# Graph attention: VectorE and GpSimd share the leaky rule of two steps in every second chunk

**Profile.** One profiled execution on the slowest core, in us unless ns is written; L12 is line 12 of the kernel. 1 busy time (PEld: TensorE's weight loads), 2 busy tenths in 40 slices (PEclk: granted clock), 3 DMA queues, 4 the chain that ended last, 5 costly groups with the idle time before them and its releaser, 6 DMA issues.

```text
span 1138.4 us, 17136 instructions
## 1 busy us (share of the span) xinstructions
PE 1032.0 (91%) x5696; PEld 348.3 (31%) x5760; DVE 835.1 (73%) x1915; ACT 1043.4 (92%) x874; POOL 879.9 (77%) x729
## 2 busy tenths in 40 slices
PE   5688999999999999999999999999999999999874
PEld 3132333333333333333333333323333333333211
DVE  3877778787787787787787877877877877777400
ACT  2088999999999999999999999999999999999994
POOL 6565786977978877978869779788778797686674
PEclk9599999999999999999999999999999999999997
DMA  7792851737634554627516376345556275233000
GB/s 187 201 281 43 202 145 33 185 68 192 161 75 133 103 168 138 173 56 185 152 52 183 68 195 161 57 150 104 160 143 173 56 175 136 66 61 67 7 10 9
DMA packets 216743, 139.81 MB, mean 123 GB/s; under 512 B 197360, under 2 KB 198512, under 8 KB 216656
## 3 DMA queue, kind: packets, MB, share of 16 engines
q1 hardware_dynamic: 214112, 137.44, 48.2%
q10 hardware_dynamic: 2544, 1.29, 0.5%
HBM read 78.28 MB, written 3.07 MB: 71 GB/s over the span
## 4 chain that ended last, share of the span: by engine, by line
PE 38%; issue 19%; ACT 17%; DVE 13%; POOL 11%; ACTq 1%; DMA 1%; DVEq 0%; POOLq 0%
ACT exps L590 13%; PE turn L838 12%; PE scores L935 10%; PE attended L863 10%; DVE masked_out L623 7%; POOL exps L432 6%; PE scores L933 5%; ACT exps L547 3%; DVE masked_out L610 2%; POOL normed L494 2%; POOL mask L425 2%; DVE masked_out L632 2%; DVE shift_rows L668 1%; PE turn L798 1%; POOL rstd L489 1%
## 5 line engine op out<-in xcount | busy, mean ns | idle before, releaser
L432 POOL TENSOR_TENSOR exps<-exps,mask_t 128x1024 f32<-128x1024 f32 (+3 forms) x248 | 518.5, 2093 | 197.4 <-ACT exps L590 190.5
L590 ACT ACTIVATE exps<-scores 128x1024 f32<-128x1024 f32 (+3 forms) x576 | 553.8, 1015 | 45.4 <-PE scores L935 43.7
L547 ACT ACTIVATE exps<-exps 128x2048 f32<-128x2048 f32 (+3 forms) x288 | 543.4, 1887 | 6.2 <-POOL exps L432 1.9
L623 DVE CUSTOM_DVE_ANT_0 masked_out<-turn,mask 128x1024 bf16<-128x1024 f32 (+1 forms) x368 | 449.9, 1223 | 121.0 <-PE turn L838 109.7
L935 PE MATMUL scores<-q_stack,k_stack 108*128 108x512 bf16 (+3 forms) x1152 | 392.4, 376 | 20.2 <-ACT exps L590 11.7
L838 PE MATMUL turn<-k_stack,q_stack 96*128 96x512 bf16 (+1 forms) x1128 | 362.0, 383 | 40.3 <-DVE halves L623 17.7
L863 PE MATMUL attended<-exps,values 128*32 128x512 f32 (+3 forms) x2304 | 303.6, 597 | 2.2 <-ACT exps L547 2.2
L632 DVE CUSTOM_DVE_ANT_0 masked_out<-turn,mask 128x476 bf16<-128x476 f32 (+1 forms) x368 | 239.3, 650 | 51.2 <-PE turn L838 46.4
L933 PE MATMUL scores<-mask_t,eye_b 128*128 128x512 bf16 (+3 forms) x592 | 222.0, 375 | 7.0 <-ACT exps L590 7.0
L838 PEld LDWEIGHTS turn<-k_stack,q_stack 96*128 96x128 bf16 (+1 forms) x1128 | 95.9, 100 | 320.2 <-DVE halves L623 116.9
L935 PEld LDWEIGHTS scores<-q_stack,k_stack 108*128 108x128 bf16 (+1 forms) x1152 | 108.1, 100 | 178.7 <-ACT exps L590 66.5
(11 more groups left out here) (83 smaller groups left out, 369.2 us busy)
## 6 DMA issues: line engine op xcount, KB each, us to landing
adj_in<-in_adj_dram SPq DMA_DIRECT2D x88, 750.0 KB, 5.8
q_stack<-part SPq DMA_DIRECT2D x192, 46.9 KB, 2.1
k_stack<-part SPq DMA_DIRECT2D x168, 46.9 KB, 2.1
adj_in<-in_adj_dram SPq DMA_DIRECT2D x8, 468.8 KB
x_in<-in_x_dram SPq DMA_DIRECT2D x8, 352.0 KB
residual<-in_x_dram SPq DMA_DIRECT2D x16, 128.0 KB
out_dram<-normed SPq DMA_DIRECT2D x16, 128.0 KB
mask_t<-mask SPq DMA_TRANSPOSE x96, 4.2
```

Source lines behind the costliest of these rows:

```text
L432: gp.tensor_tensor(exps[m, g % EXPS, :, 0:n], exps[m, g % EXPS, :, 0:n], mask_t[m, k % 2, mt, 0:n].rearrange("m (a n) -> m a n", a=1).to_b ...
L547: act.activation(both, both, ACT.Exp, scale=SCALE).then_inc(probs_ready, 1)
L590: act.activation(exps[m, g % EXPS, :, 0:width(k)], scores[m, g % 2, :, 0:width(k)], ACT.Prelu, alpha=SLOPE).then_inc(leaky_by_act, 1)
L623: ve.tensor_tensor_reduce(out=masked_out[n, 0, 0:2 * CHUNK], in0=wide[n, :, :].rearrange("n b m -> n (b m)"), in1=mask[n, k % 2, t, 0:2 * ...
```

**Old kernel.**

| | value |
|---|---|
| median of 3 runs | 1142.08 us (1140.55 to 1142.76) |
| the profiled execution, its own time | 1140.28 us |
| span of its trace | 1138.4 us |
| granted TensorE clock, mean | 0.978 of full |
| PE busy | 1032.0 us (91%) |
| ACT busy | 1043.4 us (92%) |
| POOL busy | 879.9 us (77%) |
| DVE busy | 835.1 us (73%) |
| leaky rule on ACT, L590, x576 | 553.8 us, 1015 ns each |
| exponential on ACT, L547, x288 | 543.4 us, 1887 ns each |
| mask added by POOL, L432, x248 | 518.5 us, 2093 ns each |

**Reference program.**

```python
feats   = einsum('bnf,hfo->bhno', h, kernel)
scores  = einsum('hbnd,hbdm->hbnm', f_self, f_other)
masked  = a_h * scores
masked  = where(masked >= 0, masked, 0.2 * masked)       # the leaky rule
masked  = masked / sqrt(16)
masked  = masked + where(a_h == 0, -1e9, 0)
attn    = softmax(masked, axis=-1) * where(a_h == 0, 0, 1)
out     = relu(einsum('bhnm,bhmo->bhno', attn, feats) + bias)
result  = layernorm(x + out, axis=-1)
```

**Modification.**

`VE_STEPS` becomes a list for each of the three kinds of chunk, and steps 10 and 20 of the second chunks go into it: 16 of the 576 steps. In such a step ScalarE does no leaky rule. VectorE reads the scores from PSUM and writes 0.2 s + mask. GpSimd, in the place of its one addition of the mask, computes four times the positive part of that into a new buffer `positive`, waits for it, and adds it: 0.2 s + 0.8 s is s where s > 0, and a masked value stays near -1e30. Whoever waited for the leaky rule of such a step (TensorE for the PSUM half, the exponential) now waits for VectorE.

```diff
-    VE_STEPS = ()
+    VE_STEPS = ((), (10, 20), ())
...
+        positive = sb("positive", [TILE, 2, CHUNK])
...
         def leaky_of(g):
 
-            by_ve = len(VE_STEPS) * (g // STEPS) + sum(at <= g % STEPS for at in VE_STEPS)
-            return (leaky_by_ve, by_ve) if g % STEPS in VE_STEPS else (leaky_by_act, g + 1 - by_ve)
+            k, u = divmod(g, STEPS)
+            by_ve = ve_steps(g) + (u in VE_STEPS[k % CPG])
+            return (taken_by_ve, by_ve) if u in VE_STEPS[k % CPG] else (leaky_by_act, g + 1 - by_ve)
...
                 gp.wait_ge(*leaky_of(g))
+                if u in VE_STEPS[k % CPG]:
+                    gp.tensor_scalar(positive[m, :, 0:n], exps[m, g % EXPS, :, 0:n], 0.0, 1.0 / SLOPE - 1.0,
+                                     ALU.max, ALU.mult).then_inc(positive_ready, 1)
+                    gp.wait_ge(positive_ready, ve_steps(g) + 1)
+                    gp.tensor_tensor(exps[m, g % EXPS, :, 0:n], exps[m, g % EXPS, :, 0:n], positive[m, :, 0:n],
+                                     ALU.add).then_inc(mask_added, 1)
+                    return
...
-                    if u not in VE_STEPS:
+                    if u not in VE_STEPS[k % CPG]:
                         act.wait_ge(scores_full, g + 1)
...
-            def leaky(k, u):
-                g, m = STEPS * k + u, slice(0, rows_of(u // 2))
+            def take_scores(k, u):
+                g, mt, n = STEPS * k + u, u // 2, width(k)
+                m = slice(0, rows_of(mt))
+                ve.wait_ge(mask_turned[k % 2], 16 * CT * (k // 2 + 1))
                 ve.wait_ge(scores_full, g + 1)
                 if g >= EXPS:
 
                     ve.wait_ge(attended_done, g // 2 - EXPS // 2 + 1)
-                raw = scores[m, g % 2, :, 0:width(k)]
-                ve.scalar_tensor_tensor(exps[m, g % EXPS, :, 0:width(k)], raw, SLOPE, raw,
-                                        ALU.mult, ALU.max).then_inc(leaky_by_ve, 1)
+                ve.scalar_tensor_tensor(exps[m, g % EXPS, :, 0:n], scores[m, g % 2, :, 0:n], SLOPE,
+                                        mask_t[m, k % 2, mt, 0:n].rearrange("m (a n) -> m a n", a=1).to_broadcast(
+                                            [rows_of(mt), 2, n]), ALU.mult, ALU.add).then_inc(taken_by_ve, 1)
...
-                    if slot % 3 < 2 and slot // 3 * 2 + slot % 3 in VE_STEPS:
-                        leaky(k, slot // 3 * 2 + slot % 3)
+                    if slot % 3 < 2 and slot // 3 * 2 + slot % 3 in VE_STEPS[k % CPG]:
+                        take_scores(k, slot // 3 * 2 + slot % 3)
```

More of the change, by code:

```diff
@@ L132, in graph_attention_resnorm @@
         leaky_by_act = sem("leaky_by_act")
-        leaky_by_ve = sem("leaky_by_ve")
+        positive_ready = sem("positive_ready")
+        taken_by_ve = sem("taken_by_ve")
         probs_ready = sem("probs_ready")
@@ L255, in pool_adds, with ve_steps @@
                     if k >= 0 else 0)
+        def ve_steps(g):
+            k, u = divmod(g, STEPS)
+            return sum(len(VE_STEPS[i % CPG]) for i in range(k)) + sum(at < u for at in VE_STEPS[k % CPG])
         def leaky_of(g):
-            by_ve = len(VE_STEPS) * (g // STEPS) + sum(at <= g % STEPS for at in VE_STEPS)
-            return (leaky_by_ve, by_ve) if g % STEPS in VE_STEPS else (leaky_by_act, g + 1 - by_ve)
+            k, u = divmod(g, STEPS)
+            by_ve = ve_steps(g) + (u in VE_STEPS[k % CPG])
+            return (taken_by_ve, by_ve) if u in VE_STEPS[k % CPG] else (leaky_by_act, g + 1 - by_ve)
         parts = (part1, part2, part3)
```

**After the run.** Change in run time: +3.2%.

The kernel takes 1178.56 us (median of 6 runs, 1177.22 to 1180.04) against 1142.15 us of the kernel before in the same job: a ratio of 1.0322, 95% interval 1.0306 to 1.0337. It is slower by 3.2%; the two medians lie 36.4 us apart. The profiled execution's span is 1175.5 us against 1138.4 us.

The account below looks back on a forecast made before the run. The prediction took ScalarE to run without gaps, with GpSimd just behind and its second pass deciding. About 4 us a chunk, ScalarE's saving already spent, times 8 gave 32 us slower: about 1174 us, range 1139 to 1184.

Parts of the forecast that it names:

- The price of the pass: GpSimd's max-then-mult in the changed steps: 0.2 us fixed and 3.4 ns an element, 3.7 us for 1024.
- The price of the addition: GpSimd's addition behind the new pass: 2.14 us, so a changed step costs GpSimd 5.9 us in place of 2.14.
- Step 10: Second chunks: GpSimd would end step 10 at 534.1 us, its exponential began at 531.97, so ScalarE stands 2.2 us longer.
- About 4 us a chunk, times 8: Loss over the eight second chunks, ScalarE's saving already spent in waits: 32 us slower in all.
- 1.3 us "and more": Step 20: GpSimd ends 1.3 us behind its exponential's old start of 550.19, more once the chunk already lags.
- GpSimd's late entry into the next chunk: After a second chunk GpSimd enters the next one late, where it has no slack; no separate size given.
- Where the saving went: ScalarE sheds a leaky rule of about 1.04 us 16 times, at most 17 us, all spent in waits.
- 3.75 us for a pair of steps: In a chunk's first steps ScalarE and GpSimd both need 3.75 us for a step pair.
- The case on the other side: Pass only 1.1 to 1.5 us: step 10 neutral, step 20 returns 0.5 to 0.9 us a chunk, about 1137 us; faster 0.18.

**Why the prediction was right, and where it was off.**

**The main cause.** GpSimd's new pass (max, then mult, over 1024 f32 elements) takes 3.63 us, and it stands between the scores and the exponential in 16 steps. ScalarE's exponentials wait 29.3 us for GpSimd there, of the 36.4 us lost. With the pass left out and all else kept the kernel took 1138.18 us (ratio 0.9973); with the pass added to the kernel before and nothing else changed it took 1174.87 us (1.0297); the full change took 1178.56 us (1.0322). The forecast, 1174 us, rested on this cause, and the direction and the total hold.

**The price of the pass: right.** It was estimated at 3.7 us for 1024 elements from one small operation of the same pair, 1.08 us for 256, and not from the larger but different add-mult of 1.44 us for 1500. Measured: 3.63 us. With add in place of max and all else the same it took 1.05 us, and the kernel 1140.87 us (1.0001). So the choice of the row was the forecast, together with a fixed part taken as 0.2 us. One row of the pair cannot give a fixed part, and the rows quoted for it do not show one. The measured 3.63 us bears it out (a line through both sizes has 0.23 us fixed), as do GpSimd's smallest tensor-scalar operations, 0.20 us for 16 elements of min-max. The Trainium skill, "GPSIMD Engine Reference", section 4.1 Engine selection, calls one-input elementwise work on GpSimd "roughly line-rate". The add-mult of 1.05 us for 1024 elements, about 1 ns each, agrees with that; the max-mult of 3.63 us does not, and the measurement decides.

**The price of the addition: mis-sized.** The forecast took 2.14 us, the price of adding the bf16 mask. Adding the f32 positive part took 2.35 us, so a step costs GpSimd 6.0 us of work and not 5.9 us.

**Step 10: right where it looked.** The forecast let ScalarE stand 2.2 us longer (its own numbers, 534.1 less 531.97, give 2.1 us); the trace has a wait of 2.42 us there. With step 10 alone changed the kernel took 1161.75 us, 20.5 us above the kernel before, or 2.6 us a step in the mean. In the six middle chunks it was 2.8 to 3.3 us, since step 10 also makes the scores of steps 20 and 21 later, by 0.51 us in the chunk looked at, and the next chunk's first exponential by 0.26 us. The forecast had no term for the first of these. The timelines show it come by way of VectorE and TensorE, though no run isolated it: a small maximum on VectorE ends only 0.02 to 0.05 us after the GpSimd addition that it overlaps, and TensorE waits for the row maxima behind it, 1.22 us in place of 0.43 us.

**"About 4 us a chunk, times 8": right in the sum, mis-sized in the parts.** The six second chunks in the middle cost 5.1 to 5.9 us each, the first 2.9 us and the last 1.9 us. Against 4 us each that is 8.8 us too little in the middle and 3.2 us too much at the ends, so two errors cancel in part, and that is luck. At the ends: in the first, the kernel before already stood 0.94 us for the scores of step 11, and step 10's exponential waited only 0.53 us for GpSimd; in the last, GpSimd makes no mask tiles ahead of step 10, and the two waits are 1.71 and 1.24 us. In the middle, the wait of 1.60 us for GpSimd at step 20 was seen about rightly (1.3 us "and more"). The 1.47 us for TensorE's scores of step 21 was not: 0.9 us of it uses up the rule saved, the other 0.5 us is loss. GpSimd's late entry into the next chunk was named but given no number; there the wait grew from 0.18 to 0.72 us.

**Where the saving went: right that it is lost, incomplete in where.** The forecast saw ScalarE's saving spent in waits, without saying for whom, and GpSimd is only one of the two. With the pass left out, the exponentials of a middle second chunk began at 531.94, 550.15 and 557.42 us, against 531.97, 550.19 and 557.48 us before. ScalarE skipped two leaky rules there and gained 0.06 us. At step 10 it waited 0.38 us for TensorE's scores and 0.42 us for GpSimd's step 8, at step 20 0.90 us for TensorE's scores. The forecast also said that ScalarE and GpSimd both need 3.75 us for a pair of steps at the start of a chunk. That is GpSimd's need. ScalarE's own is 3.60 us, as its exponentials show once the mask tiles are made, so at the start of a chunk ScalarE goes at GpSimd's pace. It was 92% busy before and looked like the bound, but in these steps TensorE and GpSimd were less than a rule's length behind it.

**The case on the other side: its condition was tested, and its last step failed.** It said that with a pass of 1.1 to 1.5 us step 20 would give back 0.5 to 0.9 us a chunk and the kernel would end at 1137 us. With a pass of 1.05 us the kernel took 1140.87 us (0.9991 to 1.0011 of the kernel before): nothing came back, since ScalarE stood 1.44 us for the scores of step 21. Step 10's own exponential was neutral, as that case had it. Only the last of the eight second chunks kept its savings, 1.8 us in this run and 1.9 us with the pass left out.

**What to carry to other kernels.**

Price an operation on GpSimd by a row of the same operation pair, however small, and not by a larger row of another pair: here max-mult and add-mult, alike in all else, took 3.63 and 1.05 us. Before work is taken off the busiest engine, look for how far behind it the others are in that very step: with the new pass left out, a leaky rule of 1 us off ScalarE was worth nothing where GpSimd or TensorE delivered only just in time, and the full 0.9 us in the one chunk where both delivered early. What counts for an engine that feeds it is not its share (77% for GpSimd) but the time from its input to the consumer's need; here the margin was 1.65 us and the added work 3.8 us. And a late engine can reach the busiest one by way of others: by the timelines some 0.5 us a chunk came from GpSimd over VectorE and TensorE.

**What the runs showed of the hardware.**

- GpSimd's tensor-scalar with max and mult took 1.08 us for 256 and 3.63 us for 1024 f32 elements a partition, 3.3 ns for each further element; with add and mult 1.05 us for 1024. Two sizes give a fixed part of 0.23 us. Why max makes it slow, and whether max with another second operation is slow too, was not tried.
- GpSimd's addition of two f32 tensors took 2.35 us for 1024 elements a partition, against 2.14 us where the second one is bf16, broadcast over the two heads. Which of the two makes the difference was not tried.
- VectorE's maximum of two small f32 tensors in SBUF (`top`, 16 values a partition) took 0.17 to 0.18 us where it overlapped no addition on GpSimd, 7 times in each of the six traces. The other 16 times in each it overlapped one, and it ended 0.02 to 0.05 us after that addition every time, up to 1.82 us long.
- In the kernel after, TensorE's granted clock fell after the long wait at step 10 of the second chunk looked at. TensorE stood 2.32 us, until 551.18 us, and was busy 1.72 of 4.04 us; in the next stretch the mean granted clock was 0.63, so between its two levels of 1.2 and 2.4 GHz. It was back at 1.00 in the stretch behind. The exponentials of that time still came every 3.6 to 3.9 us, so it cost ScalarE at most some 0.3 us a chunk.

GpSimd's row for the smallest tensor-scalar operation with min and max, in the kernel before (count | busy us, mean ns of one | idle time before and what ended it):

```profile
L455 POOL TENSOR_SCALAR clipped<-top 128x16 f32<-128x16 f32 x23 | 4.6, 201 | 9.5 <-DVE top L643 7.5
```

The stretches of the second chunk looked at, in the kernel after (us, then each engine's busy time and instructions, the granted clock, the DMA share, GB/s):

```profile
548.00:552.04 4.04, 1.72 (x10) 0.69 (x8) 1.74 (x4) 3.96 (x4) 3.87 (x4) 1.00 1.05 335
552.04:556.70 4.66, 4.66 (x18) 1.23 (x17) 3.90 (x6) 4.66 (x4) 4.07 (x8) 0.63 0.97 403
556.70:560.60 3.90, 3.11 (x21) 0.97 (x19) 3.17 (x10) 3.80 (x4) 2.13 (x1) 1.00 0.00 0
```
